# Expert block: back stage ordered by layer, centred decoder weights, sigmoid-based router exponential, paced weight loads

**Trace summary.** One profiled execution on the slowest core, in us unless ns is written; L12 is line 12 of the kernel. 1 busy time (PEld: TensorE's weight loads), 2 busy tenths in 40 slices (PEclk: granted clock), 3 DMA queues, 4 the chain that ended last, 5 costly groups with the idle time before them and its releaser, 6 DMA issues. The chain is left out here.

```text
span 792.3 us, 20991 instructions; the slowest of 8 cores (770.2 to 792.3 us)
## 1 busy us (share of the span) xinstructions
PE 647.0 (82%) x8939; PEld 556.0 (70%) x8939; DVE 473.1 (60%) x1338; ACT 288.6 (36%) x812; POOL 112.8 (14%) x195
## 2 busy tenths in 40 slices
PE   5999867876899886677777777776996988999787
PEld 3679746765787785566666666665995687999676
DVE  1458489648567533577777777777213545565576
ACT  2233486323486483122222222222334343222333
POOL 0202068502312300000000000000000101800200
PEclk9778868877899998999999999999898899999999
DMA  8995000000232135600000000000891022785000
GB/s 254 332 355 202 1 0 1 1 0 2 74 113 107 68 108 185 217 3 4 3 4 4 4 3 4 4 3 4 269 341 54 1 101 55 227 271 153 4 0 6
DMA packets 13911, 70.10 MB, mean 88 GB/s; under 512 B 1536, under 2 KB 4986, under 8 KB 10490
## 3 DMA queue, kind: packets, MB, share of 16 engines
q1 hardware_dynamic: 13818, 68.76, 26.6%
HBM read 68.61 MB, written 0.15 MB: 87 GB/s over the span
## 5 line engine op out<-in xcount | busy, mean ns | idle before, releaser
L1793 PE MATMUL banks<-region,el_ht 128*32 128x256 f16 x6144 | 189.8, 277 | 60.6 <-DVE el_ht L1846 55.9
L1793 PEld LDWEIGHTS banks<-region,el_ht 128*32 128x32 f16 x6144 | 158.3, 98 | 92.1 <-DVE el_ht L1846 78.7
L1803 ACT ACTIVATE el_z<-el_z 128x96 f32<-128x96 f32 x96 | 27.2, 283 | 148.1 <-DVE el_z L1829 148.1
L2400 PE MATMUL banks<-h,region 128*128 128x196 f32 x320 | 59.5, 337 | 0.3 <-DVE region L2461 0.3
L2400 PEld LDWEIGHTS banks<-h,region 128*128 128x128 f32 x320 | 55.7, 196 | 0.7 <-DVE region L2461 0.6
L1820 DVE STREAM_TRANSPOSE el_turned<-banks 128x256 f32<-128x256 f32 x96 | 43.2, 450 | 11.6 <-PE banks L1793 8.3
L2199 POOL MEMSET region<- 49x16 f32 x2 | 0.2, 121 | 338.2 <-POOLq L1901 338.2
L1442 PE MATMUL banks<-region 128*128 128x196 f32 x256 | 46.5, 332 | 0.6 <-ACT region L1555 0.4
L1442 PEld LDWEIGHTS banks<-region 128*128 128x128 f32 x256 | 42.4, 190 | 2.2 <-issue 1.0
L1834 DVE SCALAR_TENSOR_TENSOR el_pair<-el_z 128x64 f32<-128x64 f32 x98 | 22.1, 226 | 34.7 <-ACT el_z L1803 33.6
L2449 ACT ACTIVATE m_sg<-banks 128x392 f32<-128x392 f32 x40 | 19.9, 497 | 57.6 <-PE banks L2400 57.6
(11 more groups left out here) (455 smaller groups left out, 1210.3 us busy)
## 6 DMA issues: line engine op xcount, KB each, us to landing
region<-in_m_w SPq DMA_DIRECT2D x16, 960.0 KB, 10.9
region<-in_moe_w SPq DMA_DIRECT2D x4, 2048.0 KB, 24.8
region<-in_el_wi SPq DMA_DIRECT2D x8, 1024.0 KB, 6.1
region<-in_el_wh SPq DMA_DIRECT2D x4, 2048.0 KB, 34.6
region<-in_eb_w SPq DMA_DIRECT2D x4, 1920.0 KB, 18.6
region<-m_comb SPq DMA_DIRECT2D x16, 392.0 KB
region<-in_ef_w SPq DMA_DIRECT2D x4, 1024.0 KB, 12.2
region<-m_comb SPq DMA_DIRECT2D x16, 98.0 KB
```

Of the source, the lines that this page charges most:

```text
L1793: mm = pe.matmul(ps[32 * j:32 * j + 32, d, 0:WIDE], ht[d][:, k, 32 * e:32 * e + 32], parts[:, d, k, e, j, w, :, :], start=(n == 0 and w == ...
L1803: act.activation(z[d][:, INNER], take(INNER), ACT.Tanh, scale=0.5).then_inc(s_gate[d], 1)
L2400: mm = pe.matmul(ps[:, bank(p) + j, i * TOK:(i + 1) * TOK], w[:, j, u * D:(u + 1) * D], h[:, :], start=True, stop=True)
```

**Old kernel.**

| | us |
|---|---|
| three timed runs | 792.67, 808.0, 821.47 (median 808.0) |
| profiled execution | 794.17 |
| its span on the slowest core (core 2) | 792.3 (cores: 770.2 to 792.3) |
| LSTM matmuls, core 2, first start to last start | 306.8 to 551.6 |
| back stage, core 2, first instruction to result | 555.15 to 612.21 |

**Computes.**

```python
def _expert(x, p):                     # 4 experts, D = 256
    h = _ln(relu(x @ ew1 + eb1) @ ew2 + eb2, eg, ebeta)
    ...                                # attention, 16 heads
    h = o @ aow + aob
    hf = _lstm_dir(h, wif, whf, bf)    # 49 steps, one after the other
    hb = _lstm_dir(h[:, ::-1], wibk, whbk, bbk)[:, ::-1]
    mem = concatenate([hf, hb], axis=-1)
    gate_s = sigmoid(relu(mem @ sw1 + sb1) @ sw2 + sb2)
    gate_t = tanh(relu(mem @ tw1 + tb1) @ tw2 + tb2)
    g = gate_s * gate_t
    return _ln(relu(g @ dw1 + db1) @ dw2 + db2, dg, dbeta)
...
outs = vmap(_expert)(...)
w = softmax(x @ router_w + router_b, axis=-1)
return einsum('ebsd,bse->bsd', outs, w)
```

**Patch.**

- The expert front loads ScalarE's sigmoid table ahead of its last gate tiles, and the LSTM no longer loads it. The front's TensorE ends with 6 unread matmuls, the LSTM's begins with 17; the LSTM uses PSUM banks 6 and 7 in place of 0 and 1.
- The back weights come in 16 loads, one after every second LSTM step, in the order of their use.
- The back stage does `w1` of experts 0 to 2 first, then the rest of the layers of all experts, staggered; more buffers, in used-up weights, make room.
- `dec_w2` and `dec_b2` are centred (VectorE forms the means, GpSimd subtracts them), and the centring matmul and the ScalarE copy ahead of it go.
- The router's exp(x) is formed as s/(1-s), s = sigmoid(x).
- The attention's unread matmuls (4 + 4, and 3 + 16 in its layer norm) go.

```diff
@@ attention0
-        n_pe, n_dve, n_act = stage_norm(core, centred_by_stage=True, warm=6)
+        n_pe, n_dve, n_act = stage_norm(core, centred_by_stage=True)
...
-                unread(pe, core, 6, 4)
                 pe.wait_ge(s_o, 1)
...
-                unread(pe, core, 6, 4)
                 pe.wait_ge(s_y1, 1)
@@ expert_front
                 gates(NE - 1, range(UNITS))
+                unread(pe, core, 0, 6)
...
+                act.preload_act_table_set("sigmoid_and_others")
                 keep_gates(NE - 1, range(UNITS))
@@ expert_lstm
+EB_EARLY = NE - 1
...
+                def load(step, e, sem, first, end):
+                    if step:
+                        sp.wait_ge(s_h[0], 2 * step)
+                    lo, hi = EB_COLS[first][0], EB_COLS[end][0] + EB_COLS[end][1]
+                    sp.dma_start(core.r2[:, e * N_EB + lo:e * N_EB + hi], core.a["eb_w"][e][:, lo:hi]).then_inc(sem[e], 16)
+
                 for e in range(NE):
-                    sp.dma_start(core.r2[:, e * N_EB:(e + 1) * N_EB], core.a["eb_w"][e]).then_inc(core.s_eb[e], 16)
+                    load(2 * e, e, core.s_eb, "w10", "w10")
+                    load(2 * e + 1, e, core.s_eb, "w11", "w11")
+                for e in range(NE):
+                    load(2 * NE + 2 * e, e, core.s_eb_rest, "w20", "w20")
+                    load(2 * NE + 2 * e + 1, e, core.s_eb_rest, "w21", "dw2")
...
+                unread(pe, core, 0, 17)
                 pe.wait_ge(s_zero, 1)
...
-                act.preload_act_table_set("sigmoid_and_others")
@@ expert_back, TensorE
-                for e in range(NE):
-                    more = e + 1 < NE
-                    if more:
-                        w1(e + 1, 0)
-                    decode1(e)
-                    if more:
-                        w1(e + 1, 1)
-                    decode2(e)
-                    if more:
-                        w2(e + 1, 0)
-                    centre(e)
-                    if more:
-                        w2(e + 1, 1)
-                    var(e)
+                for e in range(EB_EARLY):
+                    w1(e, 0)
+                    w1(e, 1)
+                    ...
+                w2(0, 0)
+                w2(0, 1)
...
+                w1(LAST, 0)
+                w2(1, 0)
+                w1(LAST, 1)
+                w2(1, 1)
+                decode1(0)
+                w2(2, 0)
+                decode2(0)
+                w2(2, 1)
+                decode1(1)
+                var(0)
+                w2(3, 0)
+                decode2(1)
+                w2(3, 1)
+                decode1(2)
+                var(1)
+                decode2(2)
+                decode1(3)
+                var(2)
+                decode2(3)
+                var(3)
@@ expert_back, ScalarE
-                act.activation(pr[:, :, :], pr[:, :, :], ACT.Exp).then_inc(s_exp, 1)
-                act.preload_act_table_set("sigmoid_and_others")
+                act.activation(pr[:, :, :], pr[:, :, :], ACT.Sigmoid).then_inc(s_exp, 1)
...
+                gate(3, 0)
+                squares(1)
+                gate(3, 1)
                 act.preload_act_table_set(LN_EXP)
+                decoded1(2)
+                squares(2)
+                decoded1(3)
                 act.wait_ge(s_var, LAST)
                 log_var(FIRST, kept_var[:, FIRST, :])
-                decoded1(LAST)
                 root(0, FIRST)
-                decoded2(LAST)
                 squares(LAST)
@@ expert_back, GpSimd and VectorE
+                for e in range(NE):
+                    w = halves(core.eb(e, "dw2"))
+                    pool.wait_ge(s_mean, 2)
+                    pool.tensor_tensor(w, w, w_mean[:, e, :].unsqueeze(2).broadcast_to([D, EH, D]), ALU.subtract).then_inc(s_dw, 1)
...
+                mean.link(dve.tensor_reduce(w_mean[:, :, :], every_dw2, AX.X, ALU.add))
+                mean.done(dve.tensor_scalar(w_mean[:, :, :], w_mean[:, :, :], 1.0 / D, None, ALU.mult))
```

More of the change, by code:

```diff
@@ L137, in __init__ @@
         self.s_lx = [lasting(f"input_projection_in{d}") for d in range(2)]
-        self.s_eb = [lasting(f"expert_back_in{e}") for e in range(NE)]
+        self.s_eb, self.s_eb_rest = ([lasting(f"expert_back_{n}{e}") for e in range(NE)] for n in ("first_in", "rest_in"))
         self.s_m64 = [lasting(f"m64_weights_in{k}") for k in range(M64_SLOTS)]
@@ L1792, in _ @@
                                 for j in range(4):
-                                    mm = pe.matmul(ps[32 * j:32 * j + 32, d, 0:WIDE], ht[d][:, k, 32 * e:32 * e + 32], parts[:, d, k, e, j, w, :, :],
+                                    mm = pe.matmul(ps[32 * j:32 * j + 32, 6 + d, 0:WIDE], ht[d][:, k, 32 * e:32 * e + 32], parts[:, d, k, e, j, w, :, :],
                                                    start=(n == 0 and w == 0), stop=(n == EH * NE - 1 and w == 1), tile_position=(0, 32 * j))
@@ L1819, in turn @@
                     dve.wait_ge(s_mm[d], t)
-                    dve.transpose(turned[d][:, :], ps[:, d, 0:WIDE]).then_inc(s_turned[d], 1)
+                    dve.transpose(turned[d][:, :], ps[:, 6 + d, 0:WIDE]).then_inc(s_turned[d], 1)
                 def sum_parts(t, d):
@@ L1883, in expert_back @@
         free1, free4 = core.r1[:, LA_AT + N_LA:], core.r4[:, M64_EARLY * N_M64:]
-        u0, u1, g0, g1, ud = (free1[:, EH * TOK * i:EH * TOK * (i + 1)].rearrange("p (k x) -> p k x", k=EH) for i in range(5))
-        u, g = (u0, u1), (g0, g1)
+        tiles = lambda ap, n: [ap[:, EH * TOK * i:EH * TOK * (i + 1)].rearrange("p (k x) -> p k x", k=EH) for i in range(n)]
+        u0, u1, g0, g1, ud = tiles(free1, 5)
+        u = [(u0, u1), tiles(core.eb(0, "w10"), 2), tiles(core.eb(0, "w11"), 2), (u0, u1)]
+        g = [(g0, g1), tiles(core.eb(2, "w11"), 2)]
         every = lambda ap: ap.rearrange("p (e x) -> p e x", x=TOK)
         gain, rstd = (every(free4[:, NE * TOK * i:NE * TOK * (i + 1)]) for i in range(2))
-        ys, square, kept_var = (every(core.r2[:, NE * TOK * i:NE * TOK * (i + 1)]) for i in range(3))
-        y, sq, base = sb("y", [D, TOK]), sb("sq", [D, TOK]), sb("base", [D, TOK])
+        ys, square, kept_var = (every(core.eb(e, n)[:, 0:NE * TOK]) for e, n in ((1, "w10"), (1, "w11"), (2, "w10")))
+        sq, base, w_mean, b_centred, away = sb("sq", [D, TOK]), sb("base", [D, TOK]), sb("w_mean", [D, NE, EH]), sb("b_centred", [D, NE]), sb("away", [TW, NT, NE])
         pr, mx, rt, sel = sb("pr", [TW, NT, NE]), sb("mx", [TW, 2, NT]), sb("rt", [NE, TOK]), sb("sel", [NE, NE, D])
-        s_mm1, s_u, s_mm2, s_g, s_prod, s_mmd1, s_ud, s_mmd2, s_y, s_cen_mm, s_sq, s_ys, s_var_mm, s_var, s_log, s_rstd, s_step = (
-            sem(n) for n in ("w1_mm", "u_ready", "w2_mm", "gate_ready", "product_ready", "dec1_mm", "dec_u_ready", "dec2_mm", "decoded",
-                             "centred_mm", "squared", "centred_kept", "var_mm", "var_kept", "log_var", "rstd", "step"))
+        s_mm1, s_u, s_mm2, s_g, s_prod, s_mmd1, s_ud, s_mmd2, s_sq, s_ys, s_var_mm, s_var, s_log, s_rstd, s_step, s_mean, s_dw, s_bias = (
+            sem(n) for n in ("w1_mm", "u_ready", "w2_mm", "gate_ready", "product_ready", "dec1_mm", "dec_u_ready", "dec2_mm",
+                             "squared", "centred_kept", "var_mm", "var_kept", "log_var", "rstd", "step", "dec2_mean", "dec2_centred", "bias_centred"))
         s_r, s_rd, s_exp, s_pr, s_rt_mm, s_rt, s_sel, s_wb_mm, s_gain = (sem(n) for n in (
@@ L1913, in w1 @@
                     if i == 0:
-                        pe.wait_ge(core.s_eb[e], 16)
-                    if e:
-                        pe.wait_ge(s_u, 2 * (e - 1) + i + 1)
+                        pe.wait_ge(core.s_eb[e], 32)
+                    if e == LAST:
+                        pe.wait_ge(s_u, i + 1)
                     w = core.eb(e, f"w1{i}").rearrange("p (k x) -> p k x", k=2 * EH)
@@ L1919, in w1 @@
                         for k in range(2 * EH):
-                            mm = pe.matmul(ps[:, i, m * TOK:(m + 1) * TOK], w[:, k, m * D:(m + 1) * D], mem[:, k // 2, :, k % 2, e, :],
+                            mm = pe.matmul(ps[:, 2 * (e % LAST) + i, m * TOK:(m + 1) * TOK], w[:, k, m * D:(m + 1) * D], mem[:, k // 2, :, k % 2, e, :],
                                            start=(k == 0), stop=(k == 2 * EH - 1))
@@ L1927, in w2 @@
                         pe.wait_ge(s_g, 2 * (e - 1) + i + 1)
+                    else:
+                        pe.wait_ge(s_u, 3 + i)
+                    if i == 0:
+                        pe.wait_ge(core.s_eb_rest[e], 32)
                     for m in range(EH):
                         for k in range(EH):
-                            mm = pe.matmul(ps[:, 2 + i, m * TOK:(m + 1) * TOK], halves(core.eb(e, f"w2{i}"))[:, k, m * D:(m + 1) * D], u[i][:, k, :],
+                            mm = pe.matmul(ps[:, 2 + i, m * TOK:(m + 1) * TOK], halves(core.eb(e, f"w2{i}"))[:, k, m * D:(m + 1) * D], u[e][i][:, k, :],
                                            start=(k == 0), stop=(k == EH - 1))
```

(91 more changed lines are left out.)

**Predicted.** A TensorE, VectorE and ScalarE chain bounds the LSTM, TensorE then VectorE's norm the back stage. LSTM terms sum to 6.7 us, other stages none; 6.5 us off 792 to 794 gives 787 us, range 779 to 803.

**Outcome.** Change in run time: -1.2%.

| | before | after |
|---|---|---|
| timed runs | 792.67 to 821.47 us, median 801.17 of 4 | 781.77 to 785.13 us, median 783.64 of 4 |
| ratio to before | | 0.9883, 95% interval 0.9846 to 0.9921 |
| profiled execution, slowest core | 794.17 us, span 792.3 | 785.13 us, span 783.4 |

A forecast was written before the change was run, and what follows sets the result against it.

The forecast's parts named there:

- the loads break the steps: LSTM's early steps: the back weights' loads cause TensorE's breaks; pacing them takes back 3.5 of 4.7 us.
- instruction fetches wait behind the weights: LSTM's early steps: the breaks, 1.97 us idle in one step, are instruction fetches queued behind the weights at DMA share 0.98.
- unread matmuls save the cold first step: LSTM's first step, 7.58 us because TensorE starts cold: dummy matmuls should take back 2.6 us.
- moving the table load gains 0.6 us: LSTM and front: the 1.28 us load leaves the LSTM's chain but holds the front's TensorE about 0.7 us.
- The three terms: LSTM: paced loads 3.5 us, dummy matmuls 2.6 us and the moved table load 0.6 us, together 6.7 us gained.
- the back stage gains nothing: Back stage: centring matmuls (1.3 us) go, but a serial chain starts the norm at the same time within 0.5 us.
- the attention neither gains nor loses: Attention: about 0.7 us of dummy matmuls leave its path, but a colder clock may cost as much.
- The way to the other side: LSTM's 3.5 us not regained, first mixture of experts 5 us slower at lower clock, back stage 2 us longer: 798 us.

**Why the prediction was right in its result, and where its terms were off.**

**The main cause.** The kernel is about 1.2 per cent faster (ratio 0.9883) because the LSTM stage fell from 251.56 to 243.61 us in the mean of the cores. 5.1 of these 7.95 us come from spreading the back weights' loads over the LSTM's steps. This was measured from both sides: the kernel before with only the loads paced had an LSTM stage of 246.47 us (5.09 less), and the changed kernel with the pace taken away one of 248.67 us (5.06 more) and hardly any gain left (ratio 0.9977, 0.9949 to 1.0006).

**That the loads break the steps: right, but its size was too small.** I had priced the pace at 3.5 us, out of 4.7 us of excess that I counted on core 2; in the mean of the cores it is worth 5.1. Core 2 was not typical: its breaks cost less than the mean (I estimate 4.2 us, from its stage of 251.56 us and the 247.32 of the core with the same slow first step when the loads were paced), and core 1 had a pause of 3.27 us and a stage of 253.44. And behind a long break the clock falls: in the unpaced run of the changed kernel the granted clock of core 6 was 1.00 up to the third break and 0.57 in the 8 us after it.

**That instruction fetches wait behind the weights: borne out by the packets.** The breaks are put down to "issue", lie inside a run of matmuls that waits for no semaphore, and come at the same place of a step: after 84 matmuls in all 18 cases before, after 88 in all 21 of the unpaced run. The profile of before has 70 packets of 1.15 MB on the instruction queue q8, 16.4 KB each, and a step has 128 weight loads and 128 matmuls. The packed trace has the time of each packet. At all 39 breaks TensorE went on 0.90 to 1.55 us after a q8 packet had ended. In the changed kernel and in the kernel before with paced loads, the last packet had ended at least 2.7 us ahead of that place in every step up to 345 us. On core 2 the packets beside the loads took no longer (0.9 to 1.1 us), but they started late, 7.1 and 7.4 us apart (314.43, 321.51, 328.87) and 4.9 to 5.7 us apart in the changed kernel (310.13, 315.83, 320.69). By the Trainium skill, "Runtime: NRT & Kernel Launch", section "Instruction fetch mechanics", engines are fed in blocks of 16 KiB, 256 instructions, through a DMA queue, and the cost of crossing a block is mostly hidden; the trace agrees with one block to a step, with 8939 matmuls and 8939 weight loads in the whole kernel (69.8 times 256, beside the 70 packets), and with "hidden" only while the queues are free: beside the loads a crossing cost up to 3.27 us.

**That unread matmuls save the cold first step: right, its size too large.** I had predicted 2.6 us, the excess of core 2's first step (7.58 us in place of 4.97). Core 2 had the longest first step of all cores; their mean before was 6.68 us, so 1.7 us were to be had. From the other side, the changed kernel without these matmuls had an LSTM stage of 244.96 us, 1.35 more. The slow start is not the loads' doing: with unread matmuls but no pace the first 128 matmuls took 3.68 us on every core. The Trainium skill, "TensorE: Matmul & The Clock Gate", Part 1, tells of a 1.2 GHz state that idle time brings on and sustained work ends; the trace agrees, with a granted clock of 0.72 in the first 6 us after 4.16 us without matmuls (core 3), and 1.00 from the next window on.

**That moving the table load gains 0.6 us: wrong, it gained nothing.** The LSTM's first matmul now starts 2.05 us into the stage and not 3.19, so 1.14 us came off. But in the front TensorE waited for ScalarE's table load, and I had put that wait at 0.7 us. From the start of the front's last 64 gate matmuls to the LSTM stage it now takes 14.6 us in the mean of the cores, in place of 13.2: 1.4 us back. The unread matmuls at the front's end have no part in it, as without them it took 14.6 too.

The three terms, 3.5, 2.6 and 0.6 us, were thus 5.1, 1.7 and -0.2. Their sum was 6.7 us predicted and, with what the table load costs the front, 7.95 - 1.4 = 6.6 us measured. That it fits is luck: errors of opposite sign in its terms.

**That the back stage gains nothing: right, though not by the count that I gave.** It took 56.56 us on core 2 before and after, and its norm began at the same time, 50.2 us into the stage. In the mean it grew from 56.05 to 56.59 us, since three cores had entered it at a higher clock before (55.15 us each, with 0.66 to 0.72 in the first 5 us; the other five had 0.50 to 0.55 and took 56.42 to 56.73). The four centring matmuls were worth less than their 1.3 us: in the old order without them, and with the router's sigmoid, the stage took 56.03 us, 0.5 less than with the old back stage behind the same LSTM. The order by layer then costs 0.56 us. I had said that three decoders move behind the last gate layer; two stand there in place of one. The gate layers are done some 3 us sooner, and two whole decoders, a table load and the variance then run one after the other.

**That the attention neither gains nor loses: right within the noise of those stages.** It became 1.6 us shorter in the mean, where I had said 0.7, and the mixture of experts behind it 2.4 us longer: its granted clock on core 0 was 0.51 in a window where it had been 0.99. With the unread matmuls put back the two took 57.07 us together, with them gone 57.33. The way to the other side that I had named, a mixture 5 us longer because TensorE enters it at the lower clock, came about at half of its size. Over all eight kernels profiled, the four with them had sums of 55.4 to 57.8 us and the four without 55.6 to 57.3.

**What stays open.** The ratio stands for 9.3 us (6.3 to 12.2 by its interval) of some 793, and the stages that the change meant to touch explain 6.6, less the 0.5 of the back stage. In the mean of the cores the spans of the two profiled executions differ by only 5.3 us, and on the slowest core by 8.9. The metric is the slowest core, which is another one from run to run; the stages behind the experts differ by several us from core to core and from run to run (170 to 182 us), and no run here was made for them. So the whole kernel's time does not tell how the gain divides; the stages do.

**What to carry to other kernels.**

A prefetch that is off the critical path can still stretch it: in this long unrolled loop TensorE's instructions came as DMA packets too, and they came late beside the loads. So look for "issue" idle time inside runs of matmuls while the DMA share is near 1, and spread the loads over the loop by a wait on its own semaphore. Moving a serial cost (a table load, a cold clock, a decoder) to where another engine still has work is a gain only if that engine does not wait there; walk the new order to its last chain before crediting the matmuls that it removes. Read and measure each part on all cores: here the first step's excess, read from core 2 alone, was 2.6 us where the cores' mean is 1.7, and the changed LSTM stage repeats within 0.1 us on all cores and whole runs differ by 1 per cent.

**What the runs showed of the hardware.**

- Small loads do not help by themselves: 16 loads of 256 to 640 KB issued together broke the steps as four of 1920 KB did (248.67 us for the stage).
- With the loads spread and TensorE kept busy, the LSTM stage is the same on every core to 0.05 us (243.60 to 243.65 us); before, it ranged over 3.1 us.
- The back stage, 250 us later, changed too in the kernel without the unread matmuls around the LSTM: it took 55.83 us in the mean and not 56.59, because of its first gate layers (64 matmuls in 12.6 to 12.7 us and not 13.1 to 13.7). The granted clock in the second 5 us of the stage was 0.92 to 0.95 there, and 0.75 to 0.84 in the changed kernel. With the loads unpaced it ranged from 0.74 to 1.00 from core to core. What decides the clock there was not found out.
